# First norm's root applied behind the key and query products, and a transposed, centred projection fed to the first two expert pairs

### Which function is being tuned?

```python
x = x + tanh(g_xattn[0]) * L0_xattn(layernorm(x), ctx)      # 16 heads, 375 context keys + 112 own
x = x + tanh(g_ffn[0])   * L0_ffn(layernorm(x))             # 16 experts (top 4) and a shared one
x = x + tanh(g_xattn[1]) * L1_xattn(layernorm(x), ctx, lens, ...)
x = x + tanh(g_ffn[1])   * L1_ffn(layernorm(x), ...)

def layernorm(x):                          # no weights
    return (x - mean(x)) / sqrt(var(x) + 1e-5)

def L0_xattn(x, ctx):
    q, k, v = split(x @ w_qkv.T)           # own keys and values are added to those of ctx
    ...                                    # softmax(q k / 4) v
    return out @ w_proj.T + b_proj

def L0_ffn(x):
    g = sigmoid(x @ gate_w.T)              # the four largest, normalised, weigh the experts
    h_e = silu(x @ e_win[e]) * (x @ e_vin[e])
    return sum_e weight_e * (h_e @ e_wout[e]) + shared
```

### What does the change do?

For the first norm, VectorE only subtracts the mean; `xr` holds the transposed result, and the first key and query products take `xr`. The root is broadcast by a product (`roots_of`), and multiplies the keys, the queries of groups 0 and 2, and `xr` into `xT` for the rest. Group 2's query moves from ScalarE to VectorE. Ten and three warm products become seven and two.

The projection weights are summed over their outputs on VectorE and centred on GpSimd. The projection comes out transposed (two halves of 128 outputs in banks 4 and 5), and VectorE adds `tanh(g)` times it to `xr`, which then is the centred, transposed residual. `up(0)` and `up(1)` take that; both results are multiplied by the root afterwards. A transposition back gives the rows whose variance is taken; `xs` is made from these rows and a mean, for which `mean_pe` is a product of `oT` with the weights' means. The product that sums the columns of `win` now stands between `project(2)` and `project(3)`. The gates come after `up(1)`, and `down(0)` and `down(1)` one pair later than before.

```diff
-        pre = sb("pre", [128, 4 * T])
+        pre = sb("pre", [128, 2, 4 * T])
+        proj_mean = sb("proj_mean", [128, 2, NG])
...
+            pool.wait_ge(s["wps_dve"], 1)
+            link(g.tensor_scalar(proj_mean[:, 1, :], proj_mean[:, 0, :], 1.0 / D, None, ALU.mult))
+            for group in range(NG):
+                g.tensor_scalar(wproj[:, group, :], wproj[:, group, :], proj_mean[:, 1, group:group + 1], 0.0, ALU.subtract,
+                                ALU.add).then_inc(s["wpc_pool"], 1)
...
-            act.wait_ge(s["kq_dve"], 2)
-            query_out(2, 5)
...
-            act.wait_ge(s["cnt_pe"], 1)
-            a.activation(wdep[0:T, 0, :], bank(5)[0:T, 0:T], ACT.Relu, bias=neg1[0:T, :]).then_inc(s["dist_act"], 1)
             act.wait_ge(in_win, 16)
             for k in range(2):
                 at = slice(k * D, (k + 1) * D)
                 last = a.activation(win[:, at], win[:, at], ACT.Copy, scale=win[:, 2 * D + k:2 * D + k + 1])
             last.then_inc(s["win_act"], 1)
+            act.wait_ge(s["cnt_pe"], 1)
+            a.activation(wdep[0:T, 0, :], bank(6)[0:T, 0:T], ACT.Relu, bias=neg1[0:T, :]).then_inc(s["dist_act"], 1)
...
+            def roots_of(norm, at):
+
+                pe.wait_ge(s["diag_dve"], norm)
+                mm(bank(at)[:, 0:T], ones[0:T, :], root_diag[0:T, :], start=True, stop=True).then_inc(s["roots_pe"], 1)
...
             def project(g):
-                last = mm(bank(4)[0:T, 0:D], oT[:, g, :], wproj[:, g, :], start=g == 0, stop=g == NG - 1)
+
+                pe.wait_ge(s["wpc_pool"], g + 1)
+                for c in range(2):
+                    last = mm(bank(4 + c)[:, 0:T], wproj[:, g, c * 128:(c + 1) * 128], oT[:, g, :],
+                              start=g == 0, stop=g == NG - 1)
                 if g == NG - 1:
                     last.then_inc(s["pj_pe"], 1)
...
-            xc_t(0, 4)
+            xc_t(4)
             keep_warm(WARM_X0, 7)
             pe.wait_ge(s["xT_out"], 1)
             pe.wait_ge(s["pads"], 2)
             pe.wait_ge(in_qk[0], 16)
-            heads_of(0, 0, 5)
-            heads_of(0, 1, 5).then_inc(s["kq_pe"], 1)
-            pe.wait_ge(in_qk[1], 16)
-            heads_of(1, 0, 6).then_inc(s["kq_pe"], 1)
+            heads_of(0, 0, 5, xr)
+            roots_of(1, 7)
+            heads_of(0, 1, 5, xr).then_inc(s["kq_pe"], 1)
             pe.wait_ge(in_k, 16)
             pe.wait_ge(s["kq_dve"], 2)
             scores(0)
             scores(1)
-            heads_of(1, 1, 4).then_inc(s["kq_pe"], 1)
+            pe.wait_ge(in_qk[1], 16)
+            pe.wait_ge(s["xT_out"], 2)
+            heads_of(1, 0, 6, xT).then_inc(s["kq_pe"], 1)
+            heads_of(1, 1, 4, xT).then_inc(s["kq_pe"], 1)
             own_v()
             pe.wait_ge(s["kq_act"], 2)
             scores(2)
...
-            pe.wait_ge(in_proj, 80)
             pe.wait_ge(s["o_pool"], 1)
             project(0)
...
             project(2)
-            pe.wait_ge(s["o_dve"], 1)
-            project(3)
-
             pe.wait_ge(s["win_act"], 1)
             for k in range(2):
                 last = mm(bank(2)[:, 0:D], ones[:, :], win[:, k * D:(k + 1) * D], start=k == 0, stop=k == 1)
             last.then_inc(s["win_pe"], 1)
+            pe.wait_ge(s["o_dve"], 1)
+            project(3)
             keep_warm(WARM_X1, 7)
-            xc_t(1, 3)
-            keep_warm(WARM_GATE, 7)
-            pe.wait_ge(s["xT_out"], 2)
+            pe.wait_ge(s["xT_out"], 3)
+            for c in range(2):
+                last = tr(bank(3)[0:T, c * 128:(c + 1) * 128], xr[:, c * T:(c + 1) * T], ident)
+            last.then_inc(s["x1_pe"], 1)
...
-                from_ = xT if b else xr
+                from_ = xr if b < 2 else xT
                 for i in range(4):
                     into, e = divmod(i, 2)
-                    if b == 0 and i == 2:
-                        pe.wait_ge(s["diag_dve"], 1)
-                        mm(bank(1)[:, 0:T], ones[0:T, :], root_diag[0:T, :], start=True, stop=True)\
-                            .then_inc(s["roots_pe"], 1)
...
+            up(0)
+            pe.wait_ge(s["dist_act"], 1)
+            for g in range(NG):
+                last = mm(bank(7)[0:T, 0:1], oT[:, g, :], proj_mean[:, 1, g:g + 1], start=g == 0, stop=g == NG - 1)
+            last.then_inc(s["mean_pe"], 1)
+            roots_of(2, 6)
+            up(1)
+            pe.wait_ge(s["roots_dve"], 2)
+            pe.wait_ge(s["xT_out"], 4)
             gates()
-            for b in range(1, NB):
+            up(2)
+            pe.wait_ge(s["x1_dve"], 1)
+            down(0)
+            for b in range(3, NB):
                 up(b)
+                if b == 3:
+                    down(1)
                 down(b - 1)
-                if b == 1:
...
+            def root_rows(norm, at):
+
+                dve.wait_ge(s["root"], norm)
+                v.tensor_scalar(root_diag[0:T, :], ident[0:T, 0:T], rs[0:T, norm - 1, 1:2], None, ALU.mult)\
+                    .then_inc(s["diag_dve"], 1)
+                dve.wait_ge(s["roots_pe"], norm)
+                v.tensor_copy(roots[:, :], bank(at)[:, 0:T]).then_inc(s["roots_dve"], 1)
+                dve.wait_ge(s["roots_dve"], norm)
+
+            def scale_xT():
+
+                v.tensor_tensor(xT[:, :].rearrange("p (k t) -> p k t", t=T), xr[:, :].rearrange("p (k t) -> p k t", t=T),
+                                roots[:, :].unsqueeze(1).broadcast_to([128, 2, T]), ALU.mult).then_inc(s["xT_out"], 1)
+
+            def first_query(g):
+
+                v.scalar_tensor_tensor(out=queries[:, g, :], in0=bank(5)[:, T:2 * T], scalar=mask[g // 2], in1=roots[:, :],
+                                       op0=ALU.mult, op1=ALU.mult).then_inc(s["kq_dve"], 1)
...
-            normalise(0)
-            xT_out(0, 4)
+            link(v.bn_stats(moments[0:T, 0, 0:6], xs[0:T, :]))
+            v.bn_aggr(moments[0:T, 0, 6:8], moments[0:T, 0, 0:6]).then_inc(s["stat_dve"], 1)
+            dve.wait_ge(s["stat_dve"], 1)
+            v.tensor_scalar(xc[0:T, 0:D], xs[0:T, :], moments[0:T, 0, 6:7], None, ALU.subtract).then_inc(s["xc"], 1)
+            dve.wait_ge(s["xT_pe"], 1)
+            v.tensor_copy(xr[:, :], bank(4)[:, 0:2 * T]).then_inc(s["xT_out"], 1)
+            root_rows(1, 7)
             dve.wait_ge(s["kq_pe"], 1)
-            dve.wait_ge(in_cst, 16)
-            v.tensor_copy(keys[:, 0, S:KEYS], bank(5)[:, 0:T]).then_inc(s["kq_dve"], 1)
-            v.tensor_scalar(queries[:, 0, :], bank(5)[:, T:2 * T], mask[0], None, ALU.mult).then_inc(s["kq_dve"], 1)
+            v.tensor_tensor(keys[:, 0, S:KEYS], bank(5)[:, 0:T], roots[:, :], ALU.mult).then_inc(s["kq_dve"], 1)
+            first_query(0)
+            dve.wait_ge(s["xT_out"], 1)
+            scale_xT()
+            first_query(2)
...
+            dve.wait_ge(in_proj, 80)
+            v.tensor_reduce(proj_mean[:, 0, :], wproj[:, :, :], AX.X, ALU.add).then_inc(s["wps_dve"], 1)
             for g in range(NG):
                 inverse_of(g)
...
-            link(v.scalar_tensor_tensor(out=xs[0:T, :], in0=bank(4)[0:T, 0:D], scalar=tg[0:T, 0:1], in1=xs[0:T, :],
-                                        op0=ALU.mult, op1=ALU.add))
-            link(v.bn_stats(moments[0:T, 1, 0:6], xs[0:T, :]))
-            v.bn_aggr(moments[0:T, 1, 6:8], moments[0:T, 1, 0:6]).then_inc(s["stat_dve"], 1)
-            dve.wait_ge(s["stat_dve"], 2)
-            v.tensor_scalar(xc[0:T, 0:D], xs[0:T, :], moments[0:T, 1, 6:7], None, ALU.subtract).then_inc(s["xc"], 1)
-            dve.wait_ge(s["xT_pe"], 2)
-            v.tensor_copy(xr[:, :], bank(3)[:, 0:2 * T]).then_inc(s["xT_out"], 1)
-            dve.wait_ge(s["root"], 2)
-            v.tensor_scalar(root_diag[0:T, :], ident[0:T, 0:T], rs[0:T, 1, 1:2], None, ALU.mult).then_inc(s["diag_dve"], 1)
-            dve.wait_ge(s["roots_pe"], 1)
-            v.tensor_copy(roots[:, :], bank(1)[:, 0:T]).then_inc(s["roots_dve"], 1)
-            dve.wait_ge(s["roots_dve"], 1)
             dve.wait_ge(s["xT_out"], 2)
-            v.tensor_tensor(xT[:, :].rearrange("p (k t) -> p k t", t=T), xr[:, :].rearrange("p (k t) -> p k t", t=T),
-                            roots[:, :].unsqueeze(1).broadcast_to([128, 2, T]), ALU.mult).then_inc(s["xT_out"], 1)
-            dve.wait_ge(s["up_pe"], 1)
-            v.tensor_tensor(pre[:, :].rearrange("p (k t) -> p k t", t=T),
-                            bank(0)[:, 0:4 * T].rearrange("p (k t) -> p k t", t=T),
-                            roots[:, :].unsqueeze(1).broadcast_to([128, 4, T]), ALU.mult).then_inc(s["pre_dve"], 1)
+            v.scalar_tensor_tensor(out=xr[:, :].rearrange("p (k t) -> p k t", t=T), in0=PS[:, 4:6, 0:T], scalar=tg[:, 0:1],
+                                   in1=xr[:, :].rearrange("p (k t) -> p k t", t=T), op0=ALU.mult, op1=ALU.add).then_inc(s["xT_out"], 1)
...
+            def unscaled(b):
+
+                dve.wait_ge(s["up_pe"], b + 1)
+                v.tensor_tensor(pre[:, b, :].rearrange("p (k t) -> p k t", t=T),
```

(77 more changed lines are left out.)

### What does the profiler show before the change?

The page is one execution under the profiler, slowest core; times in us unless marked ns, Lnnn a source line. Parts: engine busy times, 40 slices in busy tenths (PEclk is TensorE's granted clock), DMA queues, the critical chain, the costliest instruction groups (busy, mean ns, idle before and its releaser), DMA issues.

```text
span 83.4 us, 1924 instructions; the slowest of 8 cores (79.8 to 83.4 us)
## 1 busy us (share of the span) xinstructions
PE 70.1 (84%) x611; PEld 50.8 (61%) x611; DVE 49.6 (60%) x125; ACT 36.8 (44%) x67; POOL 18.6 (22%) x43
## 2 busy tenths in 40 slices
PE   1997890999899799686889999999999889889650
PEld 0324550358778487472779999999999545344440
DVE  3132219875765135735279788873889457689750
ACT  0700141004775745549423363695496711705620
POOL 5038792981021003184200000000000002300000
PEclk9999999957999999999999999999999999999999
DMA  0799996655999779789897999850000000000001
GB/s 0 143 182 302 239 262 130 235 147 104 211 266 306 232 200 320 212 179 373 306 351 197 297 285 305 255 197 8 0 4 0 0 8 0 0 0 0 0 0 55
DMA packets 5371, 13.15 MB, mean 158 GB/s; under 512 B 769, under 2 KB 1618, under 8 KB 5362
## 3 DMA queue, kind: packets, MB, share of 16 engines
q1 hardware_dynamic: 4930, 12.44, 51.7%
q10 hardware_dynamic: 432, 0.60, 3.6%
HBM read 12.92 MB, written 0.11 MB: 156 GB/s over the span
## 4 chain that ended last, share of the span: by engine, by line
PE 58%; DVE 14%; DMA 11%; issue 8%; SPq 2%; ACT 1%; DVEq 1%; POOL 1%; POOLq 0%; ACTq 0%
PE banks L717 19%; DMA lens_sb<-lens 11%; PE banks L728 10%; PE banks L566 6%; PE banks L551 6%; PE banks L575 5%; DVE nm L832 3%; PE banks L593 2%; PE banks L582 1%; PE banks L789 1%; PE banks L558 1%; PE banks L586 1%; PE banks L769 1%; DVE xs L942 1%; ACT h L507 1%
## 5 line engine op out<-in xcount | busy, mean ns | idle before, releaser
L593 PE MATMUL banks<-onesb 128*128 128x512 bf16 x49 | 15.0, 434 | 1.9 <-POOL keys L305 1.9
L717 PE MATMUL banks<-xT,ffn_sb 128*128 128x112 f32 x128 | 15.7, 276 | 0.0
L717 PEld LDWEIGHTS banks<-xT,ffn_sb 128*128 128x128 f32 x128 | 15.3, 192 | 0.3
L551 PE MATMUL banks<-keys,queries 32*112 32x487 f32 x32 | 8.7, 693 | 2.3 <-DVE nm L832 2.0
L832 DVE TENSOR_REDUCE nm<-banks 112x2 f32<-112x974 f32 x8 | 9.2, 1164 | 1.8 <-PE banks L551 1.8
L593 PEld LDWEIGHTS banks<-onesb 128*128 128x128 bf16 x49 | 5.1, 106 | 8.1 <-issue 5.1
L728 PE MATMUL banks<-ffn_sb,hT 128*112 128x256 f32 x36 | 9.4, 383 | 0.3 <-DVE xs L942 0.3
L402 ACT ACTIVATE probsT<-banks 125x896 f32<-125x896 f32 x6 | 5.5, 917 | 9.2 <-PE banks L566 9.1
L566 PE MATMUL banks<-shifted,turned_keys 32*125 32x112 f32 x128 | 8.3, 299 | 0.4 <-issue 0.4
L942 DVE SCALAR_TENSOR_TENSOR xs<-banks,gsg,xs 112x256 f32<-112x256 f32 x16 | 7.7, 482 | 1.0 <-DVE gsg L968 0.2
L566 PEld LDWEIGHTS banks<-shifted,turned_keys 32*125 32x125 f32 x128 | 7.2, 206 | 0.5 <-issue 0.4
(11 more groups left out here) (171 smaller groups left out, 103.8 us busy)
## 6 DMA issues: line engine op xcount, KB each, us to landing
ffn_sb<-ffn SPq DMA_DIRECT2D x9, 512.0 KB, 5.8
ffn_sb<-ffn SPq DMA_DIRECT2D x9, 256.0 KB, 6.1
w_sb<-w SPq DMA_DIRECT2D x4, 512.0 KB, 5.6
rows_sb<-rows SPq DMA_DIRECT2D x1, 784.0 KB, 8.2
wqk_sb<-wqk ACTq DMA_DIRECT2D x2, 256.0 KB, 5.3
vraw<-vctx SPq DMA_DIRECT2D x1, 384.0 KB, 10.7
keys<-kctx SPq DMA_DIRECT2D x1, 375.0 KB, 7.8
win_sb<-win SPq DMA_DIRECT2D x1, 257.0 KB, 5.4
```

Of the source, the lines that this page charges most:

```text
L551: last = mm(bank(j)[0:T, 0:KEYS], queries[strip, g, :], keys[strip, g % 2, 0:KEYS], start=True, stop=True)
L593: mm(bank(to), onesb[:, 0:128], onesb[:, :], start=True, stop=True)
L717: last = mm(bank(b % 3)[:, i * T:(i + 1) * T], ffn[:, b, at:at + HID], from_[:, k * T:(k + 1) * T], start=k == 0, stop=k == 1)
```

### What were the times without the change?

| | |
|---|---|
| time, median of 3 runs | 87.14 us (84.02 to 88.18) |
| the profiled execution's own time | 84.96 us |
| its span on the slowest core (4) | 83.4 us (the cores: 79.8 to 83.4) |
| granted TensorE clock, mean of a core | 0.974 to 0.996 |
| busy on that core: TensorE, VectorE, ScalarE, GpSimd | 84%, 60%, 44%, 22% of the span |
| chain that ended last | PE 58%, DVE 14%, DMA 11%, issue 8% |
| of it by line | expert `up` products L717 18.7%, `lens` transfer 11.1%, `down` products L728 9.7% |

### What was predicted before the run?

It took VectorE's wait for `lens`, the serial chain behind the attention, then VectorE's expert work as bounds: 0 at the start, TensorE's 0.85 us mostly taken back, net 0 to 0.8, likely 0.3 us faster; 86.6 us, range 84.0 to 88.2.

### What happened to the run time?

Change in run time: +6.8%.

The changed kernel took 89.9 us (median of four runs, 89.7 to 90.47). Beside it the kernel before took 85.84 us in the median. The ratio is 1.068, with a 95% interval of 1.057 to 1.078: slower, and clear of noise. The comparison leaves disturbed runs out, so it is not the ratio of the two medians.

A forecast was written before the change was run, and what follows sets the result against it.

The forecast's parts named there:

- the sentence on the other side: Strongest way to slower: column sums and centring delay the divisions, or ranking starts over 1 us later; up to 1 us, 88.1.
- The start gains nothing, as VectorE waits for `lens` anyway: At the start, products come about 1 us forward, into VectorE's 2.61 us wait for `lens`; counted as 0.
- The extra VectorE work there takes about 0.7 us: At the start, VectorE's added work takes about 0.7 us and fits into its wait for `lens`.
- `up(0)` starts 1.4 us earlier, with 0.85 charged for the `win` product: Behind the attention, about 1.5 us leaves, about 1.0 stays; `win` is charged 0.85; `up(0)` starts near 38.75, 1.4 earlier.
- VectorE takes the gain back in the expert stage: Ranking starts near 44.9, not 44.43; `hidden(3)` ends at 53.5, `down(3)` starts about as before; TensorE's 0.85 us becomes waiting.

### Why was the prediction wrong?

I forecast 86.6 us, range 84.0 to 88.2, for a kernel before that had been measured at 87.14. (The steps add up to a gain of 0.3 us, so to 86.8; the 86.6 does not follow from them.) The time was 89.9 us, and the kernel before took 85.84 beside it.

**The main cause is the centring of the projection weights on GpSimd, ahead of the divisions.** This is the step that failed: the forecast's sum had no term for it, without a reason given, and it stood only in the sentence on the other side, where it and a late ranking together were to cost at most 1 us. The four instructions take 4.53 us (1.13 each for 256 columns). The three divisions that the projection needs are behind them in GpSimd's list, TensorE waits 2.66 us, and after that its granted clock is at half in the projections, the last denominator and the `win` product. With the same centring written as multiply and add, the four took 2.16 us, this half clock was gone on all eight cores, the way from the value products to the first `up` fell from 9.05 to 5.5 us, and the kernel took 86.09 us, 3.8 us less (3.2 by the ratios to the kernel before in each session). Of these 3.6 us in that stretch some 1.6 are the half clock: the one core that kept its clock behind the slow centring, in a run with more warm products at the start, needed 7.36 us there, against 8.9 in the median.

The pair of operations makes the length. In one trace, subtract-and-add on 256 columns takes 1.13 us, also while VectorE stands idle, and multiply-and-add on 256 columns 0.38 us (three value strips in 1.15 us). The kind of operand does not: multiply-and-add with two columns as operands, on the keys, took 0.74 us for 500 columns, the same per column as the strips with two constants. (Whether it is the subtraction or the pairing that is slow was not tested.) The Trainium skill, "GPSIMD Engine Reference", § 3.1 Elementwise, gives about 1.8 cycles an element as the best case at 1.2 GHz. By that, 256 columns are 0.38 us, an estimate that the multiply-and-add of the value strips meets (0.38) and the subtract-and-add misses threefold (1.13).

**The second cause is TensorE's clock in the first scores.** The prediction left out the cut of the warm products, ten and three to seven and two. After the change the first eight score instructions took 1.86 to 1.98 instead of 1.09 us on six of eight cores; before, 1.98 on one. With ten and three put back alone, they took 1.09 us on all eight, and the kernel took 87.68 us, 2.2 less. It is not the cut alone: with the warm products still few, but GpSimd's memsets held back so that the diagonal matrix came 1.7 us sooner, six of eight cores had 1.09 us, and the median core ended 2.3 us earlier. The slowest gained only 0.6, and the time stayed at 89.5 us. Two of the changed kernel's cores kept full clock with nearly the same start. So which cores fall differs with the core and the run, and the slowest of eight sets the time. The Trainium skill, "TensorE: Matmul & The Clock Gate", § What's actually happening, has the number of products at the lower clock, at a kernel's start, differ from run to run of one kernel. The trace shows the like across the cores of one run: six with half clock in the first scores, two without.

With both mended, the centring by multiply and add and the warm products at ten and three, the kernel took 84.36 us, against 85.92 for the kernel before beside it.

Point by point:

- **The start gains nothing, as VectorE waits for `lens` anyway.** Right, at equal clock. The row maxima start at 12.2 us before and 12.3 after. The value products end at 29.9 and 30.3 us on the two cores with full clock after, and at 29.6 on the one core of the kernel before that kept it throughout. What the step lacked was the clock.
- **The extra VectorE work there takes about 0.7 us.** Wrong. The diagonal matrix alone took 1.96 us, and 0.27 once GpSimd's memsets waited for it. The Trainium skill names a reason: "VectorE: DVE Perf Modes", § Mode 2×_2P, has a `tensor_scalar` from SBUF to SBUF use both read ports, and "GPSIMD Engine Reference", § 1 Specifications, has GpSimd and VectorE share these interfaces. The trace agrees, 1.96 against 0.27 us. Its cost is that of the clock in the second cause; by itself it changed the time by 0.4 us (89.5), within the noise, and on five of eight cores the scores then waited for the transfer of the keys.
- **`up(0)` starts 1.4 us earlier, with 0.85 charged for the `win` product.** Right as a mechanism: with the centring by multiply and add the way from the value products to the first `up` shrank from 7.1 to 5.5 us, a gain of 1.6. With the slow centring it grew to 9.05.
- **VectorE takes the gain back in the expert stage.** Right in kind, too small. The ranking began 6.15 us behind the first `up`, as forecast (4.28 before). But I had `hidden(3)` end and `down(3)` start about 14.75 us behind it; they came at 15.4 and 15.6, and the whole stage went from 40.8 to 43.3 us. I missed that the sum of absolute weights moves behind `down(2)`, so that VectorE waits 0.41 us for it ahead of `add_on(1)`. Moving it and `up(4)` ahead of `down(2)` gave back 0.5 us, and TensorE's wait of 1.36 us only moved one `down` on.

With centring and warm products mended, what is left is a start that holds its clock on more cores, 1.7 us gained ahead of `up(0)`, and 2.4 us lost behind it. So far as these runs tell, the change's idea is worth about nothing; its two side effects made it slow.

### What carries over to other kernels?

Work that is moved to an idle engine stands in that engine's list: look at what is behind it, and take its length from a row with the same pair of operations, not from one of the same size. Between two forms that give the same values, the row decides (here 1.13 against 0.38 us). Products that compute nothing are not free to go: putting four back gained 2.2 us here (87.68 against 89.9), since several cores had fallen to half clock, and the slowest core sets the time. Where a stage is set by a serial chain on one engine, filling another's wait only moves the wait.

### What did the runs show of the hardware?

- GpSimd's centring of 128 x 256 f32 took 1.13 us with (subtract, add) and 0.54 with (multiply, add), the latter beside VectorE's reciprocals. The same multiply-and-add form took 0.38 on 125 x 256 earlier in the trace, and another pair, (add, max), 0.67 on only 112 x 112.
- A VectorE instruction of 112 x 112, from SBUF to SBUF, took 1.96 us beside two GpSimd memsets of 0.95 us each, and ended as the second did (8.40 and 8.32 us). On all eight cores it ended 0.06 to 0.08 us behind the second memset, so it was not let in between the two. Without them it took 0.27.
- A wait of 1.2 us on TensorE ahead of the gates was followed by half clock on four of eight cores (0.57 in the 4 us behind it on one), at a cost of 1.6 us. The same wait left the clock at 1.00 on four others.
